# Building a neighbour table by one-hot matmuls: lane one-hots made sixteen at a time on VectorE, values multiplied on GpSimd in place of ScalarE

## What was changed

VectorE compares the lanes of 16 tiles with the lane numbers in one `tensor_tensor` of 128 x 2048, both inputs read by broadcast, and then makes the 16 column one-hots singly as before. GpSimd multiplies the 16 lane one-hots by their values in one `tensor_tensor` of 128 x 2048. TensorE waits for the product of a batch and then goes through its 16 tiles. Lane one-hots and products are held for two batches, column one-hots for 32 tiles. ScalarE has no part in the stage any more.

```diff
-            RING = 8
             BATCH = 16
-            oh_l = [d.sb(f"oh_l{k}", [P, P], F16) for k in range(RING)]
-            oh_p = [d.sb(f"oh_p{k}", [P, P], F16) for k in range(RING)]
+            RING = 2 * BATCH
+            oh_l = [d.sb(f"oh_l{h}", [P, BATCH, P], F16) for h in range(2)]
+            oh_p = [d.sb(f"oh_p{h}", [P, BATCH, P], F16) for h in range(2)]
             oh_c = [d.sb(f"oh_c{k}", [P, WIN], F16) for k in range(RING)]
-            lane_e = d.sb("lane_e", [P, EU, EX, CHAINS])
+            lane_h = d.sb("lane_h", [P, EU, EX, CHAINS], F16)
+            BATCHES = ETILES // BATCH
...
-                        with dve.Fori(0, ETILES // BATCH) as i:
-                            for k in range(BATCH):
-                                n = w * ETILES + i * BATCH + k
-                                at = bass.ds(i * BATCH + k, 1)
-
-                                dve.wait_ge(summed, n + 1)
-                                dve.tensor_scalar(oh_l[k % RING][:, :], c.iota_h[:, 0:P], flat(lane_e)[:, at], None, ALU.is_equal).then_inc(made, 1)
-                                dve.tensor_scalar(oh_c[k % RING][:, :], c.iota_h[:, :], flat(col)[:, at], None, ALU.is_equal).then_inc(made, 1)
+                        with dve.Fori(0, BATCHES // 2) as i:
+                            for h in range(2):
+                                j = w * BATCHES + i * 2 + h
+                                dve.wait_ge(valued, j + 1)
+                                dve.tensor_tensor(oh_l[h][:, :, :], flat(lane_h)[:, bass.ds((i * 2 + h) * BATCH, BATCH)].unsqueeze(2).to_broadcast([P, BATCH, P]),
+                                                  c.iota_h[:, 0:P].unsqueeze(1).to_broadcast([P, BATCH, P]), ALU.is_equal).then_inc(laned, 1)
+                                for k in range(BATCH):
+                                    n = w * ETILES + (i * 2 + h) * BATCH + k
+
+                                    dve.wait_ge(summed, n + 1)
+                                    dve.tensor_scalar(oh_c[h * BATCH + k][:, :], c.iota_h[:, :], flat(col)[:, bass.ds((i * 2 + h) * BATCH + k, 1)],
+                                                      None, ALU.is_equal).then_inc(made, 1)
...
-                @block.scalar
-                def _(act):
...
-                                act.wait_ge(made, n * 2 + 2)
-                                act.activation(oh_p[k % RING][:, :], oh_l[k % RING][:, :], ACT.Copy,
-                                               scale=flat(val_c)[:, bass.ds(i * BATCH + k, 1)]).then_inc(valued, 1)
+                @block.gpsimd
+                def _(pool):
+                    pool.sem_inc(valued, 2)
...
+                                pool.wait_ge(laned, j + 1)
+                                pool.wait_ge(summed, j * BATCH + BATCH)
+                                pool.tensor_tensor(oh_p[h][:, :, :], oh_l[h][:, :, :],
+                                                   flat(val_c)[:, bass.ds((i * 2 + h) * BATCH, BATCH)].unsqueeze(2).to_broadcast([P, BATCH, P]),
+                                                   ALU.mult).then_inc(valued, 1)
...
+                                pe.wait_ge(valued, j + 3)
+                                for k in range(BATCH):
+                                    n = w * ETILES + (i * 2 + h) * BATCH + k
+                                    pe.wait_ge(made, n + 1)
+                                    pe.matmul(window[:, :], oh_p[h][:, k, :], oh_c[h * BATCH + k][:, :], start=False, stop=True,
+                                              skip_group_check=True).then_inc(summed, 1)
```

More of the change, by code:

```diff
@@ L545, in build_neighbour_table @@
             seq, made, valued, summed, stored = (d.sem(x) for x in ("seq", "made", "valued", "summed", "stored"))
+            laned = d.sem("laned")
             flat = lambda t: t[:, :, :, :].rearrange("p u x q -> p (u x q)")
@@ L551, in _ @@
                     dve.tensor_tensor(col[:, :, :, :], place[:, :, :, :, 0], place[:, :, :, :, 1], ALU.add).then_inc(seq, 1)
-                    dve.tensor_copy(lane_e[:, :, :, :], place[:, :, :, :, 2]).then_inc(seq, 1)
+                    dve.tensor_copy(lane_h[:, :, :, :], place[:, :, :, :, 2]).then_inc(seq, 1)
                     dve.tensor_single_scalar(n_win[:, :], g.first_chunk[:, NT:NT + 1], WIN // ROUNDS - 1, ALU.add).then_inc(seq, 1)
@@ L576, in _ @@
                         dve.tensor_scalar(col[:, :, :, :], col[:, :, :, :], -float(WIN), None, ALU.add).then_inc(seq, 1)
-                @block.scalar
-                def _(act):
[L580 to L585, removed]
-                                act.wait_ge(made, n * 2 + 2)
-                                act.activation(oh_p[k % RING][:, :], oh_l[k % RING][:, :], ACT.Copy,
-                                               scale=flat(val_c)[:, bass.ds(i * BATCH + k, 1)]).then_inc(valued, 1)
+                @block.gpsimd
+                def _(pool):
+                    pool.sem_inc(valued, 2)
+                    pool.wait_ge(g.windows_known, 1)
+                    wins = pool.value_load(n_win[0:1, 0:1], min_val=1, max_val=max_w)
+                    with pool.Fori(0, wins) as w:
+                        with pool.Fori(0, BATCHES // 2) as i:
+                            for h in range(2):
+                                j = w * BATCHES + i * 2 + h
+                                pool.wait_ge(laned, j + 1)
[3 more added lines that the diff above has]
+                                                   ALU.mult).then_inc(valued, 1)
                 @block.tensor
@@ L599, in _ @@
                         pe.matmul(window[:, :], zeros[:, 0:P].bitcast(F16), zeros[:, :].bitcast(F16), start=True, stop=True)
[L600 to L605, removed]
+                        with pe.Fori(0, BATCHES // 2) as i:
+                            for h in range(2):
+                                j = w * BATCHES + i * 2 + h
+                                pe.wait_ge(valued, j + 3)
[4 more added lines that the diff above has]
+                                              skip_group_check=True).then_inc(summed, 1)
                 @block.sync
```

## What the kernel has to compute

```python
edge_index = jnp.stack([src, dst])
x = x + _L0_gnn_ref(_layernorm(x), ..., src, dst)      # rows=src, cols=dst
...
# inside the first layer: everything is summed by the key "rows"
s = jnp.einsum('edh,edh->eh', q[rows], k[cols])
m = jax.ops.segment_max(s, rows, num_segments=n)
e = jnp.exp(s - m[rows])
z = jax.ops.segment_sum(e, rows, num_segments=n)
attn = e / z[rows]
out = jax.ops.segment_sum(attn[:, None, :] * v[cols], rows, num_segments=n)
...
# the second layer does the same with dst as the key and src as the value
ex = jnp.exp(e - m[dst])
alpha = ex / jax.ops.segment_sum(ex, dst, num_segments=n)[dst]
out = jax.ops.segment_sum(h[src] * alpha[:, :, None], dst, num_segments=n)
```

## The kernel as it stood

| what | before |
|---|---|
| median of 3 runs | 4603.83 us |
| the profiled execution, its span | 4598.55 us, 4596.9 us |
| scatter of table s, first and last column one-hot | 388 us, 565 us after the start |
| scatter of table d, first and last column one-hot | 962.0, 1138.4 us |
| 962 to 1139 us: VectorE, ScalarE, TensorE, GpSimd busy | 176.72, 163.68, 159.26, 0.00 us of 177 |
| 962 to 1139 us: granted TensorE clock | 0.99 of full speed |
| matmul into the window, table d | 416 of 394 ns |
| product by the values on ScalarE, table d | 416 of 401 ns |

### Its profile

One profiled execution on the slowest core, in us unless ns is written; L12 is line 12 of the kernel. 1 busy time (PEld: TensorE's weight loads), 2 busy tenths in 40 slices (PEclk: granted clock), 3 DMA queues, 4 the chain that ended last, 5 costly groups with the idle time before them and its releaser, 6 DMA issues. The chain is left out here.

```text
span 4596.9 us, 66612 instructions
## 1 busy us (share of the span) xinstructions
PE 2817.4 (61%) x14559; PEld 1983.2 (43%) x14560; DVE 2510.5 (55%) x7051; ACT 1513.6 (33%) x4485; POOL 1787.8 (39%) x1809
## 2 busy tenths in 40 slices
PE   5288852888635555546599933555555555555379
PEld 3263232732323333324499932343333333333267
DVE  6789967899458887723311123444444444444421
ACT  0436804368047777711144411010111101100134
POOL 0000000000077777720022242777775677777200
PEclk9999955999867766655599976776776676777579
DMA  0241001510367777720222222444443343444100
GB/s 7 68 159 43 3 17 59 164 38 14 123 169 203 198 195 191 192 66 17 62 72 73 73 66 69 102 100 101 101 101 67 94 100 100 100 101 98 59 19 22
DMA packets 269153, 413.89 MB, mean 90 GB/s; under 512 B 98337, under 2 KB 192053, under 8 KB 268721
## 3 DMA queue, kind: packets, MB, share of 16 engines
q0 software_dynamic: 98256, 295.59, 24.5%
q1 hardware_dynamic: 169124, 116.08, 8.4%
q10 hardware_dynamic: 1728, 1.72, 0.1%
HBM read 373.41 MB, written 39.84 MB: 90 GB/s over the span
## 5 line engine op out<-in xcount | busy, mean ns | idle before, releaser
L1077 PE MATMUL gt_part<-gt_wv,all_ident 128*128 128x260 f32 x1920 | 732.1, 547 | 654.2 <-DVE gt_wv L980 654.2
L897 POOL DMA_INDIRECT gt_rows<-h_rows,gt_idx x960 | 1005.4, 1047 | 314.4 <-issue 299.8
L1077 PEld LDWEIGHTS gt_part<-gt_wv,all_ident 128*128 128x128 f32 x1920 | 497.0, 271 | 889.2 <-DVE gt_wv L980 789.2
L1077 PE MATMUL att_part<-att_wv,all_ident 128*128 128x264 f32 x960 | 380.5, 564 | 331.0 <-ACT att_wv L1059 172.8
L897 POOL DMA_INDIRECT att_rows<-kv_rows,att_idx x480 | 505.7, 1054 | 148.6 <-issue 143.4
L1054 ACT ACTIVATE gt_wv<-gt_score 128x20 f32<-128x20 f32 x240 | 57.1, 238 | 1220.5 <-DVE gt_score L974 1220.5
L1077 PEld LDWEIGHTS att_part<-att_wv,all_ident 128*128 128x128 f32 x960 | 253.7, 277 | 457.8 <-DVE att_wv L980 303.3
L1059 ACT ACTIVATE att_wv<-att_rows,att_wv 128x32 f32<-128x32 f32 x1920 | 419.9, 308 | 3.9
L953 DVE TENSOR_TENSOR gt_prod<-gt_rows,gat_own 128x16 f32<-128x16 f32 x240 | 42.1, 176 | 582.4 <-SPq L875 559.0
L980 DVE TENSOR_TENSOR gt_wv<-gt_rows,gt_wv 128x1024 f32<-128x1024 f32 x240 | 292.7, 1220 | 0.7 <-ACT gt_wv L1054 0.4
L885 POOL DMA_INDIRECT at_own<-q_rows,all_order_s x25 | 24.5, 978 | 522.6 <-POOLq L713 515.3
(11 more groups left out here) (453 smaller groups left out, 5740.4 us busy)
## 6 DMA issues: line engine op xcount, KB each, us to landing
ixbs_parts_bc<-key_parts_s SPq DMA_DIRECT2D x28, 1024.0 KB, 6.8
ixbd_parts_bc<-key_parts_d SPq DMA_DIRECT2D x28, 1024.0 KB, 6.6
ex_w<-in_W SPq DMA_DIRECT2D x16, 1024.0 KB, 7.5
gt_rows<-h_rows,gt_idx POOLq DMA_INDIRECT x960, 2.9
att_rows<-kv_rows,att_idx POOLq DMA_INDIRECT x480, 3.8
y_rows<-ex_y POOLq DMA_DIRECT2D x55, 128.0 KB, 2.0
kv_rows<-qv_kv_all SPq DMA_DIRECT2D x5, 1300.0 KB, 6.5
gt_idx<-neighbours_d SPq DMA_DIRECT2D x240, 2.0 KB
```

The lines of the kernel that those rows point to most:

```text
L897: pool.indirect_dma_start(out=rows[:, k, r, :], out_offset=None, in_=table, in_offset=bass.IndirectOffsetOnAxis(ap=idx[:, k, r:r + 1], axi ...
L1077: last = pe.matmul(part[:, k, 0:h * av], c.ident[:, :], wv[:, k, r, :, :].rearrange("p h f -> p (h f)"), start=(r == 0), stop=(r == ROUNDS ...
```

## A guess before measuring

VectorE was taken to bound the scatter; its 6.4 us and GpSimd's 3.9 adding to 10.3 us per batch cost 185 us over 52 batches, about 195 with the drain: 4800 us, range 4600 to 4880.

## Timing with the edit

Run time went up by 3.1%.

The changed kernel takes 4747.96 us (median of 8 runs, 4742.25 to 4756.55) against 4604.22 us for the kernel before (8 runs): 1.031 times as long, 95% interval 1.0299 to 1.0322.

The account below looks back on a forecast made before the run.

Parts of the forecast that it names:

- The main cause: In the scatter, GpSimd's product and VectorE's comparisons exclude each other from SBUF, so times add: 3.5 us more per batch; 3 chances in 4.
- The rival, free overlap: In the scatter, GpSimd's product hides under VectorE's 6.4 us per batch: about 4595 us; no separate chance given.
- Its second half: Overlap plus f16 lane comparison at twice the bf16 rate, 1.1 us: batch 5.3 us, kernel some 4535; over 0.3% faster 0.09.
- VectorE bounded the scatter before: In the scatter before the change, VectorE sets the pace: 425 ns per tile, 6.80 us per sixteen, nothing queueing before ScalarE.
- The batch: Sixteen tiles of the changed scatter: VectorE's 6.4 us plus GpSimd's 3.9 make 10.3 us, 3.5 more than before.
- the 3.9 that was stretched from 128 and 256 elements: GpSimd's product of 2048, from its select's 292 ns for 128 and 533 for 256: 1.9 ns per element, 3.9 us.
- The drain: At each table's end TensorE has up to sixteen matmuls of 394 ns after the last product, up to 6 us.
- the 0.35 and 18 us: VectorE's own gain in the scatter from one batched lane comparison: 0.35 us less per batch, 18 us over 52 batches.
- 3.5 us over 52 batches: The scatter's loss if GpSimd's and VectorE's times add: 3.5 us more per batch, put at 185 us over 52.

## Review

### Why the prediction was right, and which of its terms were off

**The main cause, as forecast: GpSimd's product holds VectorE up for nearly as long as it lasts.** The forecast was slower, 4800 us with 4600 to 4880 as range, because GpSimd's product of 128 x 2048 and VectorE's comparisons would keep each other from SBUF and their times would add; the kernel takes 4748 us. In the changed kernel's timeline a column one-hot, 342 ns at the median, lasts 3.70 us when it begins 0.17 us after a product of 3.71 us, once in nearly every batch of 16 tiles. A batch takes 9.76 us instead of 6.80; over 52 batches that is 154 us, and the two scatters grew by 155.7. With the products put back on ScalarE, everything else left, the kernel took 4597.7 us, within 0.5% of the kernel before (4605.7 us, 14 runs). With a product on GpSimd added to that which no instruction waits for, it took 4753.1 us. Half that product gave 4665.6 us and a batch of 8.04 us, between 6.40 without one and 9.75 with a whole one. So the exclusion is shown, and that it grows with the product.

The Trainium skill, page "SBUF — State Buffer", section "Who interferes with whom", says that a VectorE instruction in a two-port mode and a GpSimd instruction take the shared ports each for its whole length. The trace agrees (3.70 us beside 3.71). It does not show the mode of an instruction or the port; that SBUF is where the two meet is supported by the run in which the column comparison read f32 lane numbers from PSUM, where no one-hot took over 746 ns and each product its own 3.6 us, but that run changed the format and the rate with the place.

**The rival, free overlap (4595 us, or 4535 with a faster comparison), did not happen.** Its second half fails on its own: the f16 comparison of 2048 elements took 2.28 us, the rate of the kernel's bf16 comparison of 4096 elements in 4422 ns and not twice that.

**That VectorE bounded the scatter before was right.** With the products back on ScalarE a batch follows VectorE's own 6.40 us, while ScalarE has its sixteen done in 4.78 us when they come in a row. So little was to be won by batching the lane one-hots: in that run the two tables' scatters became 5.0 and 6.6 us shorter, and the kernel 0.07% to 0.49% faster than before (95% interval).

**What was mis-sized: the forecast was 52 us too high.**

- The batch. It was put at 6.4 + 3.9 = 10.3 us, and it takes 9.76, which is 28 us and more over 52 batches. The product is 3.65 to 3.71 us, close to the 3.9 that was stretched from 128 and 256 elements. The larger part is that the times do not add in full: a product of 3.7 us costs the batch 3.35. The trace shows where the rest goes: VectorE's held one-hot begins 0.17 us after the product, and the next one follows it after 3.62 us (1067.41 to 1071.03) in place of 0.26. So the first 0.17 us of the product and the held one-hot's own 0.26 are not lost.
- The drain, the time that TensorE needs at the end of a table. Up to 6 us per table were allowed for its last sixteen matmuls. From the last column one-hot to the conversion of the window it is 2.2 us (1288.8 to 1291.0), against 1.4 before: TensorE began on the last batch when the last product was done, at 1285.76 us, while VectorE, held up until then, still had 3 us of one-hots to make. With the products on ScalarE, where nothing holds VectorE up, the drain is 5.1 us (1127.3 to 1132.4), near the allowance.
- A gain that was not foreseen: the stretch between the two tables became 5.9 us shorter, told below.
- Two slips of a few us in the sum itself. A batch of 6.4 us is 0.40 us less than 6.80, 21 us over 52 batches, and not the 0.35 and 18 us that the forecast gave for VectorE alone; and 3.5 us over 52 batches are 182 us and not 185.

### What to carry to other kernels

Before giving GpSimd an elementwise operation "for free" beside VectorE, ask what VectorE does meanwhile: here 16-bit comparisons from SBUF stood still for nearly the whole of each product, so 3.7 us on the idle engine cost 3.35 us on the busy one. A cheap test is a spare operation that nothing waits for. An idle ScalarE is the better place for such a product, since here it ran beside VectorE without holding it up.

### What else the runs showed

**The hold works in the other direction, too.** In the run where GpSimd made a product that nothing waits for, the first product of table d came when VectorE was 0.9 us into its column one-hots; timeline, VectorE and GpSimd:

```profile
1040.78 2.28 DVE L570 TENSOR_TENSOR ixcd_oh_l<-ixcd_lane_h,all_iota_h 128x2048 f16<-128x2048 f16 x1
1042.99 4.28 DVE L576 TENSOR_SCALAR ixcd_oh_c<-all_iota_h,ixd_col 128x512 f16<-128x512 f16 x16
1043.92 9.02 POOL L611 TENSOR_TENSOR ixcd_spare_p<-ixcd_spare_l,ixd_val_c 128x2048 f16<-128x2048 f16 x1 [11.55 <-DVE ixcd_oh_l L570]
1047.19 2.28 DVE L570 TENSOR_TENSOR ixcd_oh_l<-ixcd_lane_h,all_iota_h 128x2048 f16<-128x2048 f16 x1
```

VectorE goes on undisturbed to its next lane comparison and through it, and the product takes 9.02 us instead of 3.6. In every run with products on GpSimd whose column one-hots read SBUF this befell the first product of each table and no other: 6.80 and 6.85 us in the changed kernel, 8.52 and 9.02 with the product that nothing waits for, 7.53 and 7.30 with half of that. With the lane numbers in PSUM the first took 3.60 us like the rest. How far into the one-hots a product begins does not decide it: the changed kernel's third product of table d began 1.1 us into them (1057.13 to 1058.23), took 3.76 us, and a column one-hot was held for 3.69. Why the first one differs stays open.

**A comparison with two inputs in SBUF is held up as well.** In the changed kernel the third lane comparison of table d met the second product, which followed the first at once, and took 5.58 us instead of 2.28; timeline, in which both products stand in one line:

```profile
1044.64 10.42 POOL L595 TENSOR_TENSOR ixcd_oh_p<-ixcd_oh_l,ixd_val_c 128x2048 f16<-128x2048 f16 x2 [217.54 <-DVE ixcd_oh_l L569]
1051.63 5.58 DVE L569 TENSOR_TENSOR ixcd_oh_l<-ixcd_lane_h,all_iota_h 128x2048 f16<-128x2048 f16 x1 [3.60 <-POOL ixcd_oh_p L595]
```

In the run with f32 lane numbers in PSUM, a lane comparison that met the last 0.85 us of a product took 3.00 us instead of 2.27. So it is not only the column comparisons, the faster ones per element (0.26 us for 512 against 2.2 for 2048), that are held.

**GpSimd starts late after a reduction over partitions.** In the kernel before, GpSimd's only work between its two reductions over partitions was two small iotas (running numbers) at the start of the second table, and VectorE waited 6.4 us for them; the waits of VectorE (us in total, times, longest), 600 to 700 us:

```profile
DVE ixad_skey L260 <- POOL ixad_chunk_f L240: 6.4, 1, 6.4
```

In the changed kernel that wait is gone, and instead the first product of each table starts 7.2 us after its lane one-hots (1037.42 to 1044.64), where it costs VectorE 3.6 us. With the products back on ScalarE, VectorE's wait is there again (6.7 us), and the stretch between the tables takes 396.6 us. So the changed kernel moved the delay from a place where all of it counted, and this fits the 5.9 us by which the stretch became shorter. A long rest of GpSimd is not what delays it: with the product that nothing waits for, GpSimd had filled a tile 11.6 us earlier, and the first product of table d was 7.2 us late all the same. No run leaves the reduction out, so that it is the cause is not shown. The Trainium skill, page "GPSIMD Engine Reference", section "Instruction dispatch", has some 6 us for loading an operation's code at its first call; the traces show the delay (VectorE's wait of 6.4 us, and 7.2 us ahead of a first product), and not what fills it.
